# A conditioned transformer block: another order of the work in its first stage

### Which function is being tuned?

```python
emb = einsum('btc,dc->btd', _activation_quant(c), _weight_quant(w_proj)) + b_proj
scale, shift = split(emb, 2)
x = x * rsqrt(mean(x * x) + 1e-6) * rms_weight * (1 + scale) + shift
shift, scale = split(cond @ ada1_w + ada1_b, 2)
h = layer_norm(x, ln1_g, ln1_b) * (1 + scale) + shift
q, k, v = h @ wq + bq, h @ wk + bk, h @ wv + bv        # rotary on q and k
x = x + softmax(q k^T / 4) v @ wo + bo                  # 16 heads of 16
x = x + gelu(ada_norm(x, cond, ada2, ln2) @ ff_w1 + ff_b1) @ ff_w2 + ff_b2
```

### What does the change do?

The condition is no longer loaded transposed: TensorE transposes the loaded row and ScalarE copies it out. The weight sums come ahead of the bias rows on ScalarE and VectorE; an embedding ends with its bias instead of starting with it; the bias of q and k is lowered on GpSimd. The first half of the first embedding goes ahead of the ada products, all but one of which follow the second half, and the second embedding goes behind the turn. The filler matmuls are 20 at the start (10 before), 2 ahead of the turn (6) and none behind it (3). w2 is rounded in two pairs of pieces behind the first stacks.

```diff
-WARM = {"mean": 10, "turn": 6, "affine": 3, ...}
+WARM = {"start": 20, "turn": 2, "affine": 0, ...}
 # sync
-            sp.dma_start(condT[:], cond_t.rearrange("(k p) b -> p k b", p=P)).then_inc(ld["cond"], 16)
 # gpsimd
+            gp.memset(ones_r[:].bitcast(F32), 1.0).then_inc(zeroed, 1)
             pool.dma_start(brow, bias_row.to_broadcast([BIAS_ROWS, 4 * D])).then_inc(ld["brow"], 16)
             gp.memset(lower_row[:], -1.0).then_inc(row_chosen, 1)
-            gp.memset(ones_r[:].bitcast(F32), 1.0).then_inc(zeroed, 1)
...
             inverse_rms(0)
+            pool.wait_ge(brow_rounded, 2)
+            gp.tensor_scalar(brow_neg, brow_r[:, brow_qk].bitcast(F32), lower_row[:], None, ALU.mult).then_inc(brow_turned, 1)
+            pool.wait_ge(brow_turned, 1)
+            gp.tensor_tensor(brow_r[:, brow_qk], brow_neg, brow[:, brow_qk], ALU.add).then_inc(brow_qk_ready, 1)
 # scalar
+            act.wait_ge(ld["wp"], 16)
+            nc.scalar.activation(wpq[:, 0], wp[:, 0], ACT.Abs, accum_out=w_st[:, 0:1]).then_inc(w_summed, 1)
             act.wait_ge(ld["brow"], 16)
             nc.scalar.copy(brow_r[:, brow_emb], brow[:, brow_emb]).then_inc(brow_rounded, 1)
-            nc.scalar.copy(brow_r[:, brow_qk], brow[:, brow_qk]).then_inc(brow_rounded, 1)
-            act.wait_ge(ld["wp"], 16)
-            nc.scalar.activation(wpq[:, 0], wp[:, 0], ACT.Abs, accum_out=w_st[:, 0:1]).then_inc(w_summed, 1)
+            act.wait_ge(c_turned, 1)
+            nc.scalar.copy(condT[:], s_bank[0][:, 0:KD * NB].rearrange("p (k b) -> p k b", k=KD)).then_inc(c_ready, 1)
...
             nc.scalar.copy(rows[:, R_RMS:R_BV], s_bank[0][:, 0:D]).then_inc(rows_ready, 1)
+            nc.scalar.copy(brow_r[:, brow_qk], brow[:, brow_qk]).then_inc(brow_rounded, 1)
...
             affine(0, 0, (0,))
-            for i in range(W_QUARTERS):
-                upper_weight("2", i)
             for t in range(NT):
                 upper(0, t)
             stack(0, range(4))
+            for i in range(2):
+                upper_weight("2", i)
             affine(1, 0, (0, 1))
             stack(0, range(4, 6))
+            for i in range(2, W_QUARTERS):
+                upper_weight("2", i)
             stack(0, range(6, 8))
 # vector
-            dve.wait_ge(row_chosen, 2)
-            lower_bias(1, brow_emb)
-            lower_bias(2, brow_qk)
             dve.wait_ge(ld["wp"], 16)
             v.tensor_reduce(w_st[:, 3:4], wp[:, 1], AX.X, ALU.add, apply_absolute_value=True).then_inc(w_summed_dve, 1)
...
+            v.tensor_scalar(w_st[:, 1:2], total, share, EPS_Q, ALU.mult, ALU.max).then_inc(w_mean, 1)
             v.tensor_scalar(w_st[:, 4:5], total, -0.5 * share, -0.5 * EPS_Q, ALU.mult, ALU.min).then_inc(w_bounds, 1)
             v.tensor_scalar(w_st[:, 2:3], total, 0.5 * share, 0.5 * EPS_Q, ALU.mult, ALU.max).then_inc(w_bounds, 1)
-            v.tensor_scalar(w_st[:, 1:2], total, share, EPS_Q, ALU.mult, ALU.max).then_inc(w_mean, 1)
...
             ternary(0)
-            below_minus_half(1)
             dve.wait_ge(cq_upper, 1)
             v.tensor_tensor(cq_lo[:], cq_raw[:], cq_hi[:].bitcast(F32), ALU.subtract).then_inc(cq_lower, 1)
+            dve.wait_ge(row_chosen, 2)
+            dve.wait_ge(brow_rounded, 1)
+            v.scalar_tensor_tensor(out=brow_r[:, brow_emb], in0=brow_r[:, brow_emb].bitcast(F32), scalar=lower_row[:],
+                                   in1=brow[:, brow_emb], op0=ALU.mult, op1=ALU.add).then_inc(brow_ready, 1)
+            below_minus_half(1)
             ternary(1)
 # tensor
-            pe.wait_ge(zeroed, 2)
-            keep_warm(WARM["mean"])
+            pe.wait_ge(zeroed, 1)
+            keep_warm(WARM["start"])
+            pe.wait_ge(zeroed, 2)
+            pe.wait_ge(w_summed_dve, 1)
+            mm(s_bank[1][:, 0:1], all_ones[:], w_st[:, 3:4], True, False)
+            pe.wait_ge(w_summed, 1)
+            mm(s_bank[1][:, 0:1], all_ones[:], w_st[:, 0:1], False, True).then_inc(wsum_done, 1)
             pe.wait_ge(ld["const"], 16)
             pe.wait_ge(c_quant, 1)
             for k in range(KD):
                 a = nc.tensor.transpose(po[:, 0, k * NB:(k + 1) * NB], cq_row[:, k * P:(k + 1) * P], ident[0:NB, 0:NB])
             a.then_inc(cq_turned, 1)
-            start_embedding(0)
-            pe.wait_ge(w_summed, 1)
-            mm(s_bank[1][:, 0:1], all_ones[:], w_st[:, 0:1], True, False)
-            pe.wait_ge(w_summed_dve, 1)
-            mm(s_bank[1][:, 0:1], all_ones[:], w_st[:, 3:4], False, True).then_inc(wsum_done, 1)
+            pe.wait_ge(ld["crow"], 16)
+            for k in range(KD):
+                a = nc.tensor.transpose(s_bank[0][:, k * NB:(k + 1) * NB], c_row[:, k * P:(k + 1) * P], ident[0:NB, 0:NB])
+            a.then_inc(c_turned, 1)
             pe.wait_ge(ld["rows"], 16)
+            pe.wait_ge(c_ready, 1)
             mm(s_bank[0][:, 0:D], all_ones[0:1, :], row).then_inc(rows_made, 1)
-            modulation(0, s2[:, 0, 0], range(KD))
-            embedding(0)
-            modulation(0, s2[:, 0, 0], range(KD, 2 * KD))
-            start_embedding(1)
-            embedding(1)
+            embedding(0, range(1))
+            modulation(0, s2[:, 0, 0], range(KD - 1))
+            embedding(0, range(1, 2))
+            modulation(0, s2[:, 0, 0], range(KD - 1, 2 * KD))
             keep_warm(WARM["turn"])
             pe.wait_ge(rows_ready, 1)
             transpose_in(xh, 0, XT_BANK[0][0], xh_ready, xt_done)
+            embedding(1)
             keep_warm(WARM["affine"])
```

More of the change, by code:

```diff
@@ L70 @@
 R_RMS, R_BV, R_BO, R_F2, R_N = 0, D, 2 * D, 3 * D, 4 * D
-WARM = {"mean": 10, "turn": 6, "affine": 3, "modulation": 2, "stacks": 5, "turn2": 6, "hidden": 5}
+WARM = {"start": 20, "turn": 2, "affine": 0, "modulation": 2, "stacks": 5, "turn2": 6, "hidden": 5}
 def build(nc, x_in, cond, cond_t, mask, wproj_t, rows_early, rows_late, vecs, bias_row, rope, ident_in,
@@ L160, in build @@
         row = early(R_BV, 1)
+        brow_neg = rot[0:BIAS_ROWS, 0, 0]
         h_raw = xh[:].rearrange("p t n -> p (t n)").rearrange("p (b k n) -> p b k n", b=NB, k=KD)
@@ L167, in build @@
         mb = [pb(f"mb{i}", [P, 2, SEQ]) for i in range(3)]
-        ld = {k: sem("ld_" + k) for k in ("crow", "cond", "wp", "rows", "late", "vec", "const", "brow", "rope", "mask",
+        ld = {k: sem("ld_" + k) for k in ("crow", "wp", "rows", "late", "vec", "const", "brow", "rope", "mask",
                                           "ada0", "ada1", "wqkv", "wo", "w1", "w2")}
@@ L175, in build @@
         w_summed, w_summed_dve, wsum_done, w_mean, w_quant = (sem(n) for n in ("w_summed", "w_summed_dve", "wsum_done", "w_mean", "w_quant"))
-        c_quant, cq_turned, cq_scaled, cq_upper, cq_lower = (sem(n) for n in ("c_quant", "cq_turned", "cq_scaled", "cq_upper", "cq_lower"))
+        c_quant, cq_turned, c_turned, c_ready, cq_scaled, cq_upper, cq_lower = (
+            sem(n) for n in ("c_quant", "cq_turned", "c_turned", "c_ready", "cq_scaled", "cq_upper", "cq_lower"))
         mod_done, emb_done, aff_ready = sem("mod_done"), sem("emb_done"), sem("aff_ready")
-        masks_ready, brow_rounded, brow_ready = sem("masks_ready"), sem("brow_rounded"), sem("brow_ready")
+        masks_ready, brow_rounded, brow_ready, brow_turned, brow_qk_ready = (
+            sem(n) for n in ("masks_ready", "brow_rounded", "brow_ready", "brow_turned", "brow_qk_ready"))
         squared, rin_s, rin_ready, gained, scaled, x1_ready = (
@@ L536, in exp @@
                     act.wait_ge(wqk_lower_pool, 1)
-                    act.wait_ge(brow_ready, 2)
+                    act.wait_ge(brow_qk_ready, 1)
                 nc.scalar.activation(prob[:, G % 2, h], score_bank(G, h), ACT.Exp, scale=1.0 / float(np.sqrt(HD))).then_inc(exped, 1)
@@ L635, in ternary @@
                                        in1=wpq[:, :, k * D:(k + 1) * D], op0=ALU.is_gt, op1=ALU.subtract).then_inc(w_quant, 1)
[L638 to L641, removed]
             dve.wait_ge(ld["crow"], 16)
@@ L1007, in project_qk @@
                         pe.wait_ge(wqk_lower_pool, 1)
-                        pe.wait_ge(brow_ready, 2)
+                        pe.wait_ge(brow_qk_ready, 1)
                     if b == 1 and t == 0:
@@ L1190, in modulation @@
             def modulation(n, dst, ms=range(2 * KD)):
-                if n == 0:
-                    pe.wait_ge(ld["cond"], 16)
                 pe.wait_ge(ld[f"ada{n}"], 16)
@@ L1203, in modulation, with embedding @@
                     a.then_inc(mod_done, 1)
[L1205 to L1214, removed]
+            def embedding(b, halves=range(2)):
+                for half in halves:
                     o = EMB_BANK[b][half]
@@ L1221, in embedding @@
                         for k in range(KD):
-                            a = mm(o, cq[:, k, b:b + 1].to_broadcast([P, P]), wq[:, k, half * D:(half + 1) * D],
-                                   False, part == 1 and k == KD - 1)
-                    a.then_inc(emb_done, 1)
```

(12 more changed lines are left out.)

### What did one profiled run look like?

One profiled execution on the slowest core, in us unless ns is written; L12 is line 12 of the kernel. 1 busy time (PEld: TensorE's weight loads), 2 busy tenths in 40 slices (PEclk: granted clock), 3 DMA queues, 4 the chain that ended last, 5 costly groups with the idle time before them and its releaser, 6 DMA issues.

```text
span 112.0 us, 2126 instructions; the slowest of 8 cores (111.3 to 112.0 us)
## 1 busy us (share of the span) xinstructions
PE 99.4 (89%) x749; PEld 84.8 (76%) x749; DVE 83.1 (74%) x205; ACT 62.6 (56%) x128; POOL 51.0 (46%) x72
## 2 busy tenths in 40 slices
PE   0805999989999899999979989999989999999990
PEld 0604799965999778798758857786858899999990
DVE  1744749799999998869777978988892696659711
ACT  4060680073474557669987997557696790326300
POOL 6990181634538087368912174299370055400000
PEclk9999999999999999999999999999999999999999
DMA  1989989463000000000000000000000000020011
GB/s 29 240 241 282 283 159 292 158 230 148 6 0 0 0 0 3 6 0 3 0 0 6 0 0 0 0 6 0 3 0 0 6 0 0 0 94 6 0 47 47
DMA packets 4816, 6.42 MB, mean 57 GB/s; under 512 B 961, under 2 KB 3396, under 8 KB 4806
## 3 DMA queue, kind: packets, MB, share of 16 engines
q1 hardware_dynamic: 4768, 6.27, 19.0%
q0 software_dynamic: 32, 0.01, 0.1%
q10 hardware_dynamic: 6, 0.00, 0.0%
HBM read 5.76 MB, written 0.52 MB: 56 GB/s over the span
## 4 chain that ended last, share of the span: by engine, by line
PE 61%; ACT 10%; DVE 10%; issue 8%; DMA 4%; POOL 3%; DVEq 0%; POOLq 0%; ACTq 0%
PE s L979 25%; PE mb L979 20%; PE po L979 8%; DMA prob<-in_bias_row 4%; PE s L1060 3%; ACT prob L538 3%; PE mb L1109 2%; DVE xh L730 2%; PE mb L997 1%; DVE h_parts L747 1%; DVE brow_r L640 1%; DVE aff L887 1%; POOL wqkv_lo L422 1%; POOL rin L332 1%; ACT apart L525 1%
## 5 line engine op out<-in xcount | busy, mean ns | idle before, releaser
L807 DVE TENSOR_REDUCE tok_q<-s 128x2 fp32r<-128x512 f32 x32 | 21.7, 687 | 3.3 <-PE s L979 2.8
L538 ACT ACTIVATE prob<-s 128x512 f32<-128x512 f32 x32 | 17.6, 600 | 4.3 <-PE s L979 4.2
L979 PE MATMUL s<-h_parts,w_hi 128*128 128x256 f32 x64 | 12.5, 287 | 0.5 <-DVE h_parts L747 0.5
L979 PEld LDWEIGHTS s<-h_parts,w_hi 128*128 128x128 f32 x64 | 10.1, 188 | 1.2 <-DVE h_parts L747 0.7
L979 PE MATMUL s<-apart,stk_q 128*128 128x256 f32 x48 | 10.4, 301 | 0.7 <-ACT apart L525 0.5
L609 ACT ACTIVATE prob<-s,vec 128x256 f32<-128x256 f32 x16 | 7.1, 472 | 5.2 <-PE s L979 5.2
L979 PE MATMUL po<-prob,val 128*32 128x256 f32 x128 | 9.8, 390 | 0.0
L979 PEld LDWEIGHTS s<-apart,stk_q 128*128 128x128 f32 x48 | 7.4, 189 | 2.7 <-issue 1.6
L979 PE MATMUL mb<-w_hi,stk_q 128*128 128x256 f32 x32 | 9.0, 283 | 0.0
L979 PE MATMUL mb<-w_lo,stk_q 128*128 128x256 f32 x32 | 9.0, 280 | 0.0
L979 PE MATMUL mb<-w_hi,apart 128*128 128x256 f32 x32 | 8.9, 280 | 0.0
(11 more groups left out here) (197 smaller groups left out, 280.6 us busy)
## 6 DMA issues: line engine op xcount, KB each, us to landing
ada_both<-in_ada SPq DMA_DIRECT2D x2, 512.0 KB, 8.8
w_raw<-in_w SPq DMA_DIRECT2D x1, 1024.0 KB, 13.1
wp_both<-in_w SPq DMA_DIRECT2D x1, 1024.0 KB, 6.1
prob<-in_wqkv SPq DMA_DIRECT2D x1, 768.0 KB, 9.0
wp_both<-in_wproj_t SPq DMA_DIRECT2D x1, 512.0 KB, 4.6
X<-in_x SPq DMA_DIRECT2D x2, 256.0 KB, 7.2
rows<-in_rows_late SPq DMA_DIRECT2D x1, 384.0 KB, 9.6
prob<-in_wo SPq DMA_DIRECT2D x1, 256.0 KB, 7.9
```

The lines of the kernel that those rows point to most:

```text
L538: nc.scalar.activation(prob[:, G % 2, h], score_bank(G, h), ACT.Exp, scale=1.0 / float(np.sqrt(HD))).then_inc(exped, 1)
L807: v.tensor_reduce(tok_q[:, b, :, head, ROW_MAX:ROW_MAX + 1], s1[:, h % 2], AX.X, ALU.max, negate=True).then_inc(maxed, 1)
L979: return nc.tensor.matmul(o, lhs, rhs, start=start, stop=stop, skip_group_check=True)
```

### How fast was the old version?

| what | before |
|---|---|
| median of three runs | 117.03 us |
| profiled execution, own time / span | 113.9 / 112.0 us |
| busy share PE, DVE, ACT, POOL | 89, 74, 56, 46% |
| DMA issue of the projection weight (line 274) | 0.74 us |
| DMA issue of the QKV weights (line 285) | 3.72 us |
| weight sums on ACT (line 553) and DVE (line 655), start | 7.35 and 8.39 us |
| first half of the ternary weight (line 634), start and length | 12.52, 0.75 us |
| row scale of the first layer norm on POOL (line 337), start and length | 19.30, 1.07 us |

### What was predicted before the run?

Up to 24 us the chain of waits through the bias row, not an engine's throughput, was taken to set the end. Terms: -4.2 (row scales) + 0.7 (second embedding, slow start) = -3.5 us, giving 113.5 us, range 111.3 to 116.3.

### What happened to the run time?

Change in run time: +4.7%.

| | before | after |
|---|---|---|
| median (range) | 116.11 us (114.11 to 117.58, 4 runs) | 119.41 us (119.40 to 119.52, 4 runs) |
| ratio, 95% interval | | 1.0468 (1.0405 to 1.0531): slower |
| profiled execution, own time / span | 113.9 / 112.0 us | 119.52 / 117.7 us |
| spans of the eight cores | 111.3 to 112.0 us | 111.6 to 117.7 us |
| row scale of the first layer norm on POOL, start | 19.30 us | 17.42 us |

The projections start 0.6 us earlier on the slowest core, and that core ends 5.7 us later. The ratios are taken from fast executions, which leaves out many in which a core lagged (before, 117.03 and 117.58 us among them, so that 1.0468 is more than the 1.028 of the medians); that lag is the effect under study, so cores are also counted over all executions.

What follows compares the result with a forecast made beforehand.

Steps and rivals of the forecast that it cites:

- the charge for a slow start of the projections: First QKV projections, 4.09 us at the faster level, may start slow with fewer fillers; 0.7 us charged together with second embedding.
- The strongest way to slower: TensorE idles while GpSimd works, projections from 24.06 to 29.75 at half speed: +5.7 against 4.2 gained, 118.5 us; slower 0.09.
- The gain in the first stage: Bias off the chain of waits before the first layer norm: row scales at 16.2 instead of 20.4, 4.2 us gained.
- The weight mean: First stage: weight sums run from 5.4 and give the mean near 7.3 us; it was ready near 11.7 before.
- The second embedding: Behind the turn: ten matmuls at the 1.2 GHz level, 2.1 us, inside the affine's 1.1; 0.7 charged with the slow start.
- w2's later rounding: Rounding w2 (2.18 us) moves into ScalarE's idle time of 2.2 and 1.3 us near 37 and 41, at almost no cost.

### Why was the prediction wrong?

It forecast 113.5 us, in a range of 111.3 to 116.3, and faster; measured were 119.41 us and a ratio of 1.0468.

The main cause is the clock of TensorE in the projections, brought on by the seven filler matmuls taken away around the turn (6 to 2 ahead of it, 3 to 0 behind). The runs show it from both sides: with those seven put back and all else as changed the kernel took 114.72 us in the median, ratio to before 1.0015 (0.9981 to 1.0050), though four of its eleven executions still took 119.6 us or longer; with only the filler counts changed, in the kernel before, it took 120.33 against 114.70 us. The 20 fillers at the start are not it: with 10 there and the rest as changed it took 119.34 us.

**The step that failed** is the charge for a slow start of the projections. The prediction put 0.7 us on the second embedding and the slow start together. On the slowest core the granted clock was 0.50 (1.2 GHz) through 12 to 38 us, the q and k projections took 7.16 us for 4.09, the v projection 2.86 for 1.61, the ada products with their fillers 3.63 for 1.97: 5.98 us together. The prediction had both halves of this, that an embedding ran at the 1.2 GHz level before and that fillers were removed, but did not ask what had brought the fast level to the projections before: there TensorE had worked with hardly a pause from 9.8 us to the last fillers, which end at 23.55.

The strongest way to slower that it named, all projections at half speed, priced at 5.7 us, is what came to pass on the slowest core: 4.32 us in the q, k and v projections and 1.66 in the ada products behind them. The idling of TensorE that it gave as the reason came to 0.92 us, ahead of the transposes. That its total for that case, 118.5 us, lies near 119.41 is in part luck: it set a gain of 4.2 us against the loss where 0.6 was left at the projections, and it began from 117.03 us, the median of three executions of 115.18 to 117.58 us, where 33 further executions of the same kernel have a median of 114.42.

The Trainium skill, "TensorE: Matmul & The Clock Gate", section "The HAM clock gate (the "warmup" mystery)", says that the slow level is the default and activity releases it, and that the hardware's watch on activity runs free of the kernel, so that the point of change varies by about 0.5 us from run to run for back-to-back matmuls. The trace agrees that the slow level comes first: the 20 fillers at the start of the changed kernel take 4.29 us on the slowest core, 0.21 each. It also fits the second: cores 0, 1 and 7 begin their projections at 23.23 us, behind the same pause of 0.92 us, and their rate rises near 34, 25 and 38 us. The spread here is far wider than that figure: within one execution the rise came near 25 us on one core and near 39 us on another.

**The gain in the first stage** was put at 4.2 us, at the row scales; it was 1.9 (they begin at 17.42 for 19.30). That GpSimd would do two bias operations and then the weight's subtraction ahead of the row scales was right as an order, and they took 1.58, 1.26 and 1.24 us for the 1.3, 1.3 and 1.25 that were put down. But on the slowest core the row scales did not wait for them: GpSimd was done at 16.97 and waited 0.45 us for the variance from VectorE, as it had waited 3.01 us for it before the change. That variance comes behind the second half of the first embedding, which TensorE ended at 15.22 us (16.55 before), and so behind the weight mean. Missed there was a VectorE step: the sums are no longer behind the bias, so the rounding of the condition on 2 partitions meets GpSimd's zeroing, and takes 2.24 us for 0.27. The weight mean, put near 7.3 us, came at 8.9. Timeline of the kernel after, then of the kernel before:

```profile
4.75 3.55 POOL L327 MEMSET apart<- 128x2048 f32 x2
...
6.20 2.24 DVE L658 TENSOR_SCALAR cq_row<-cq_row 2x256 f32<-2x256 f32 x1
...
17.17 0.17 DVE L728 TENSOR_SCALAR var<-mv 128x2 f32<-128x2 f32 x1
...
17.42 1.09 POOL L339 TENSOR_TENSOR rstd<-var,neg_half 128x2 f32<-128x2 f32 x1 [0.45 <-DVE var L728]
```
```profile
4.93 3.55 POOL L325 MEMSET apart<- 128x2048 f32 x2
...
8.99 0.27 DVE L656 TENSOR_SCALAR cq_row<-cq_row 2x256 f32<-2x256 f32 x1
```

The long one ends at 8.44, just after the zeroing at 8.30; before the change the step began after the zeroing had ended at 8.48. The kernel before held a like case: the first rounding of the condition, on the same 2x256, took 1.41 us from 3.54 us, while GpSimd was setting memory; its last step, clear of that, took 0.34. Not every VectorE operation is held up so: the sum of the weight's magnitudes lay under the same zeroing and took 0.69 us for 0.67. The Trainium skill, "SBUF — State Buffer", section "SBUF: two separate sides", says that GpSimd shares a pair of ports with some of VectorE's operations as an exclusive lock, held for a whole instruction. The trace agrees with that reading: 2.24 us under the zeroing, 0.27 clear of it. No run moved the zeroing, so this stays a reading.

**The second embedding** was put at 2.1 us, inside the 1.1 us of the affine. Ten matmuls on the slow clock lay between the transposes and the projections from 20.16 to 23.46 us, 3.3 us (each of the two bias matmuls held TensorE for 0.50 us, not 0.21), while the first rounded features were ready at 22.04: 1.4 us on the path, where 0.15 us had lain between features and projections before. That, on top, leaves 0.6 of the 1.9 us at the projections. Putting the embedding back ahead of the turn did not help (119.82 us), and left 35 of 48 cores at 115 us or later: it did not cure the clock.

**w2's later rounding** was held to be nearly free, and no row speaks against it: the stacks begin 5.46 us late, and the kernel ends 5.7 us late. With fillers in every wait of the first stage the cores whose clock was up by 23.2 us ended at 109.6 to 110.4 us, against 111.3 for the best core before, with the late rounding in place. So the new order is worth 1 to 2 us on a core whose clock is up in time; with the old fillers around the turn only about a third of the cores were (29 of 88 ended below 111 us), and the slowest decides.

What stays open: why in one execution core 1 rises near 25 us and core 7 near 38, although their matmuls from 8.7 us to the projections start within 0.01 us of each other; whether the fillers work by keeping TensorE busy or by the time at which they let the projections begin (24.05 us for 23.23 on core 0 with the seven put back), which no run separates; and which of the two groups matters more. A pause alone does not settle it: with six ahead and none behind two cores had none and were slow to 30 us, and with only the counts changed in the kernel before two cores were fast right behind a pause of 1.68 us. With the six ahead alone it took 117.06 us, with the three behind alone 119.61 us; 7 of 32 and 10 of 48 cores ended at 115 us or later, so both count and neither is enough.

### What carries over to other kernels?

Matmuls whose result nobody reads may be holding up the clock of those that follow, so removing them is to be priced at the whole dense stretch behind them at half speed: here seven matmuls, 1.5 us of work at 0.21 us each, made the difference between 114.72 and 119.41 us. With eight cores the slowest sets the time, so look at the spans of all of them: a clock that comes late on one core in five makes nearly every execution late. And before a chain is shortened, see which spans of other engines the earlier work will now meet.

### What did the runs show of the hardware that was not expected?

- Raised early, the clock did not last: with 32 fillers at the start and more in the waits, all eight cores fell to 1.2 GHz between 9 and 15 us, while PE was busy for 8.6 of the 9 us from 9 to 18.
- Three cores of one execution read a granted clock of 1.000 and ran at half rate until near 34 us; all eight of the kernel before read 1.000 and took 0.21 us for 256 columns near 19 us. That 1.00 stands for "no change recorded yet" is a reading of these rows.
- TensorE can be busy without a pause and stay at half rate: on core 3 of the changed kernel it was busy for all 19.07 us from 19.43 to 38.50, at a granted clock of 0.50.
